# Feed-forward stage of a two-layer block: scales folded into the activations, maxima taken after a transpose, and both outer convolution taps on VectorE

## Chip, cores and metric

The kernel runs on all 8 cores of one Trainium2 chip, each with 4 of the 32 sequences and a copy of the weights. The time is the device time of the slowest core, in microseconds.

## What is computed

x is [32, 256, 256]; a context of 77 rows goes with each sequence. The block is: x += attention(norm(x), ctx); x += feed-forward(norm(x)); x += attention; x += mixture of 16 experts and a shared one. The change touches the feed-forward:

```
def act_quant(x):
    scale = 127.0 / clip(max(abs(x), -1), 1e-05)          # one scale for each token
    return clip(round(x * scale), -128, 127) / scale
def weight_quant(w):
    scale = 1.0 / clip(mean(abs(w)), 1e-05)
    return clip(round(w * scale), -1, 1) / scale          # -1, 0 or 1, over the scale
h = act_quant(x) @ weight_quant(w1).T                     # 256 -> 1024
h = depthwise_conv1d(h, conv_w, pad 1, kernel 3) + conv_b # over the 256 positions
h = silu(h)
y = act_quant(h) @ weight_quant(w2).T                     # 1024 -> 256
```

## The kernel before

A core's 1024 tokens are two streams of 512 (two sequences each, T = 4 tiles of 128 tokens). Both streams run the same list of steps (`front_steps`, then `expert_steps`): norm, attention 0, feed-forward, attention 1, then 17 experts. Each engine has one in-order queue. `merge` puts the two streams' pieces into it, one piece (the instructions between two `yield`s) for each digit of that engine's string in `TURNS`; the strings are an order written out in advance, so an instruction that waits holds up all that stands behind it, of both streams. Waits are semaphores: `bank_full` and `bank_free` for the four PSUM banks A to D (512 fp32 columns) that each stream has, and named ones.

The feed-forward of a stream goes like this. `quant` finds the largest magnitude of each token (`am1`) on VectorE, rounds to integers by adding and subtracting a large number, and writes them as bf16 (`qx`, L1172). TensorE transposes them into bank A; ScalarE copies them out (`qxT`). Step `abc` spreads the token scales over all partitions by TensorE (L672) and ScalarE (`dq_b`). Then 8 blocks `ffh` m of 128 hidden channels, with channels on partitions and 512 tokens along the row:

- TensorE: two bf16 matmuls of 512 columns into bank A or B by turns (L685).
- VectorE, `dequant`: bank times `dq_b` into `hd`, a tile with a zero column at both ends of each sequence (L969); the bank is free.
- ScalarE, `conv_taps`: `hid` = middle tap and bias (L796), `tap` = left tap (L801).
- GpSimd: `hid` += `tap` (L1353).
- VectorE, `conv_right`: `hid` += right tap (L975).
- ScalarE, `ff_tanh` (L806); VectorE, `silu2`: `hid` = (tanh + 1) x `hid` (L981).

After that `magnitudes` reduces blocks 0 to 5 and then the rest over the strided dimension on VectorE (L989), TensorE transposes the result into bank C (`mx`, L693), and VectorE reduces it to a value for each token (`am2`, L1200). `sbc` spreads 127 / `am2` as before; `q2` multiplies (VectorE L1219 for even blocks, GpSimd L1358 for odd ones) and rounds (VectorE L1226); `w2` is the second product, added to x.

Elsewhere, TensorE does attention with fp32 matmuls (L598, L611, L625, L579) and the experts as three fp32r passes over hi and lo halves (L737, L751); a hi half is a ScalarE copy to fp32r, a lo half a VectorE subtraction (L1250, L1256). The expert weights are split into `w_hi` and `w_lo`, three slots for each stream, from the second attention on (`split`). GpSimd writes the ternary feed-forward weights during the first attention (L1317).

## Time and profile before

| | |
|---|---|
| median of 3 runs | 413.47 us (399.86 to 416.41) |
| the profiled execution | 401.55 us |
| its span on core 3, the slowest | 399.8 us (cores 394.0 to 399.8) |
| busy on that core | TensorE 336.4, VectorE 281.6, GpSimd 194.5, ScalarE 182.5 us |
| mean granted TensorE clock | 0.910 of full |

The span is the time from the first to the last instruction of a core; the time of an execution is a little longer. Busy times of engines overlap. Clock figures are shares of the full TensorE clock, so 1.0 is 2.4 GHz and 0.5 is 1.2 GHz, and a stretch in between has had both. In the rows PE is TensorE, PEld its weight load, DVE VectorE, ACT ScalarE, POOL GpSimd. `arena` is the scratch that holds `hid`, `hd`, `tap`, `qx` and others.

### The profile page before, as it was taken

How to read it: one execution, taken by the hardware profiler on the slowest of the kernel's cores; microseconds unless marked ns; L12 is line 12 of the kernel's file. 1: busy time of each engine (PE TensorE's matmuls, PEld its weight loads, DVE VectorE, ACT ScalarE, POOL GpSimd, SP SyncE). 2: the span in 40 equal slices, each digit the busy share in tenths (PEclk: the TensorE clock that was granted, in tenths of full speed). 3: DMA queues.
4: the chain of work that ended last, by engine and by line, in shares of the span. 5: the costliest groups of instructions: out<-in, count | busy, mean ns of one | idle time of the engine just before them, and what ended most of it. 6: DMA issues, size and time to landing. Idle time of an engine off the chain costs nothing.

```text
span 399.8 us, 5229 instructions; the slowest of 8 cores (394.0 to 399.8 us)
## 1 busy us (share of the span) xinstructions
PE 336.4 (84%) x1880; PEld 268.6 (67%) x1880; DVE 281.6 (70%) x532; ACT 182.5 (46%) x311; POOL 194.5 (49%) x146
## 2 busy tenths in 40 slices
PE   2889999993412456969999999999999999999995
PEld 2646888771201134448688888888888888888885
DVE  3429988868999989896687874675476566656653
ACT  1265264567544335242656544534353353545330
POOL 1565169224424722760560201535576668567582
PEclk9999999987565658787999989989999999999999
DMA  7973000600000001100211303151546643546003
GB/s 201 291 74 112 0 2 0 212 26 1 2 0 0 0 0 16 17 1 0 18 16 35 124 2 102 48 171 40 178 149 177 195 163 64 187 145 185 0 2 105
DMA packets 33445, 30.59 MB, mean 77 GB/s; under 512 B 22354, under 2 KB 25452, under 8 KB 33420
## 3 DMA queue, kind: packets, MB, share of 16 engines
q1 hardware_dynamic: 31620, 27.32, 24.7%
q10 hardware_dynamic: 1800, 2.94, 2.5%
q8 instruction: 15, 0.25, 0.3%
q14 instruction: 10, 0.08, 0.1%
HBM read 28.51 MB, written 1.74 MB: 76 GB/s over the span
## 4 chain that ended last, share of the span: by engine, by line
PE 65%; DVE 22%; POOL 3%; ACT 3%; issue 3%; DMA 2%; ACTq 0%; DVEq 0%; POOLq 0%
PE bank_A L737 11%; PE bank_B L737 11%; PE bank_C L751 6%; PE bank_D L751 6%; PE bank_D L625 6%; PE bank_B L651 4%; PE bank_C L611 3%; PE bank_B L598 3%; PE bank_A L598 3%; PE bank_D L579 2%; DVE arena L1120 2%; DVE mx L1114 2%; DMA att_w<-in_att_w 2%; DVE arena L1219 2%; PE bank_C L579 2%
## 5 line engine op out<-in xcount | busy, mean ns | idle before, releaser
L1373 POOL TENSOR_TENSOR u_lo<-arena,u_hi 128x512 fp32r<-128x512 f32 x34 | 49.0, 1449 | 30.3 <-ACT u_hi L922 30.2
L1250 DVE TENSOR_TENSOR w_lo<-raw_w,w_hi 128x768 fp32r<-128x768 f32 x34 | 44.2, 1305 | 26.9 <-ACT w_hi L896 26.8
L1367 POOL TENSOR_TENSOR arena<-arena 128x512 f32<-128x512 f32 x32 | 44.3, 1395 | 36.0 <-DVE arena L1266 36.0
L922 ACT ACTIVATE u_hi<-arena 128x512 fp32r<-128x512 f32 x34 | 21.3, 631 | 67.5 <-DVE arena L1278 67.4
L625 PEld LDWEIGHTS bank_D<-vals,arena 128*128 128x128 f32 (+1 forms) x320 | 40.5, 197 | 2.8 <-ACT arena L771 1.4
L771 ACT ACTIVATE arena<-bank_C 128x512 f32<-128x512 f32 (+1 forms) x48 | 24.8, 523 | 36.6 <-PE bank_C L611 36.5
L625 PE MATMUL bank_D<-vals,arena 128*128 128x51 f32 (+3 forms) x320 | 40.9, 273 | 0.7 <-ACT arena L771 0.7
L1353 POOL TENSOR_TENSOR arena<-arena 128x512 f32<-128x512 f32 x16 | 22.8, 1425 | 38.1 <-ACT arena L801 38.1
L1278 DVE SCALAR_TENSOR_TENSOR arena<-arena,bank_B 128x512 f32<-128x512 f32 x34 | 23.3, 685 | 25.5 <-POOL arena L1367 20.5
L1301 POOL TENSOR_TENSOR rstd<-var_eps,neg_half 128x4 f32<-128x4 f32 x8 | 8.6, 1073 | 60.9 <-DVE var_eps L959 60.9
L1266 DVE SCALAR_TENSOR_TENSOR arena<-arena,bank_A 128x512 f32<-128x512 f32 x34 | 23.0, 680 | 9.2 <-ACT arena L913 9.2
L611 PE MATMUL bank_C<-ident,arena 128*128 128x128 f32 (+1 forms) x160 | 27.1, 289 | 2.5 <-ACT arena L788 2.4
L611 PEld LDWEIGHTS bank_C<-ident,arena 128*128 128x128 f32 (+1 forms) x160 | 20.3, 149 | 12.6 <-ACT arena L788 4.8
L896 ACT ACTIVATE w_hi<-raw_w 128x768 fp32r<-128x768 f32 x34 | 28.0, 834 | 1.3 <-PE bank_D L751 1.2
L737 PE MATMUL bank_B<-xmT_hi,w_hi 128*128 128x512 f32 x68 | 27.8, 408 | 0.0
L737 PE MATMUL bank_A<-xmT_hi,w_hi 128*128 128x512 f32 x68 | 27.5, 404 | 0.0
L737 PE MATMUL bank_A<-xmT_lo,w_hi 128*128 128x512 f32 x68 | 27.5, 404 | 0.0
L737 PE MATMUL bank_A<-xmT_hi,w_lo 128*128 128x512 f32 x68 | 27.4, 402 | 0.0
L737 PE MATMUL bank_B<-xmT_hi,w_lo 128*128 128x512 f32 x68 | 27.3, 401 | 0.0
L737 PE MATMUL bank_B<-xmT_lo,w_hi 128*128 128x512 f32 x68 | 27.2, 401 | 0.0
L913 ACT ACTIVATE arena<-bank_A 128x512 f32<-128x512 f32 x34 | 19.5, 592 | 13.8 <-PE bank_A L737 13.7
L788 ACT ACTIVATE arena<-arena 128x924 f32<-128x924 f32 (+1 forms) x32 | 21.9, 713 | 6.0 <-DVE arena L1120 5.8
(165 smaller groups left out, 885.3 us busy)
## 6 DMA issues: line engine op xcount, KB each, us to landing
raw_w<-in_moe_w SPq DMA_DIRECT2D x34, 384.0 KB, 4.9
arena<-comb_rows SPq DMA_DIRECT2D x16, 512.0 KB, 5.0
raw_w<-in_ff_w ACTq DMA_DIRECT2D x4, 512.0 KB, 7.0
att_w<-in_att_w SPq DMA_DIRECT2D x6, 256.0 KB, 5.4
xin<-in_x SPq DMA_DIRECT2D x4, 256.0 KB, 7.3
out<-xr SPq DMA_DIRECT2D x4, 256.0 KB, 2.3
v_rows_scratch<-v_keys SPq DMA_DIRECT2D x4, 154.0 KB
v_rows<-v_rows_scratch SPq DMA_DIRECT2D x8, 72.0 KB, 2.8
```

The source lines that it names most:

```text
L598: mm = nc.tensor.matmul(bank[b][:, (lo - h0) * CTX:(hi - h0) * CTX], st.qT[:, o, t * P:(t + 1) * P], st.kblk[:, seq, o, lo - 8 * o:hi - 8 ...
L611: mm = nc.tensor.transpose(bank["C"][0:n, j * P:(j + 1) * P], st.prob[:, t % 2, r:r + n], ident[:])
L625: mm = nc.tensor.matmul(bank["D"][:, lo * VW:(hi + 1) * VW], st.probT[0:n, i, :], st.vals[0:n, t // (T // NB), c, 0:hi - lo + 1, :].rearra ...
L737: mm = nc.tensor.matmul(bank[b][:], w[:, k, :], x[:, k, :], start=j == 0, stop=j == 3 * KD - 1)
L751: mm = nc.tensor.matmul(st.yb[t // 2][:, t % 2 * D:(t % 2 + 1) * D], u[:, n % 2, t * P:(t + 1) * P], st.w2(w, n), start=n == 0 and j == 0 ...
L771: return nc.scalar.activation(out, src, func, **kw).then_inc(st.bank_free[b], 1)
L896: nc.scalar.activation(st.w_hi[:, n % SPLIT_SLOTS, :], st.raw[:, n % RAW_SLOTS, :], ACT.Copy).then_inc(st.hi_ready, 1)
L1250: nc.vector.tensor_tensor(st.w_lo[:, n % SPLIT_SLOTS, :], st.raw[:, n % RAW_SLOTS, :], st.w_hi[:, n % SPLIT_SLOTS, :].bitcast(F32), ALU.su ...
L1266: nc.vector.scalar_tensor_tensor(out=st.m_tanh[:, n % 2, :], in0=st.m_tanh[:, n % 2, :], scalar=1.0, in1=bank["A"][:], op0=ALU.add, op1=AL ...
L1278: nc.vector.scalar_tensor_tensor(out=st.m_t[:, n % 2, :], in0=st.m_tanh[:, n % 2, :], scalar=0.5, in1=bank["B"][:], op0=ALU.mult, op1=ALU. ...
L1367: nc.gpsimd.tensor_tensor(st.m_tanh[:, n % 2, :], st.m_tanh[:, n % 2, :], st.comb_b[:, c % 2, j, :], ALU.mult).then_inc(st.u_ready, 1)
L1373: nc.gpsimd.tensor_tensor(st.u_lo[:, n % 2, :], st.m_t[:, n % 2, :], st.u_hi[:, n % 2, :].bitcast(F32), ALU.subtract).then_inc(st.ulo_read ...
```

## The change

The scale of the quantised activations is multiplied in where they are rounded, so `xn` then holds round(x * s) * `dq1` in fp32. It is transposed in fp32 into banks A and B and split into `xsT_hi` and `xsT_lo` (fp32r; ScalarE, then VectorE). A block of the first product is then four matmuls in fp32r (two halves by two row blocks), its result needs no product with `dq_b`, and `abc`, `hd` and `tap` are gone. The first weights are kept as fp32r in the last stream's `w_hi`, so that stream's first split waits until both streams have read them.

ScalarE writes the middle tap with bias straight from the bank. VectorE adds the right and the left tap from the same bank, over 255 of the 256 positions of each sequence, and frees it. ScalarE's left tap and GpSimd's addition are gone. After the silu of block m, TensorE transposes the block's four token tiles into bank C or D (queued three blocks later, with matmul m + 3), and VectorE reduces that bank to `am_block`[:, :, m]; a last small reduction over the 8 blocks gives `am2`. All five strings of `TURNS` are new; in VectorE's, the first taps of stream 1 stand behind the silu of block 3 of stream 0 (its step `ffh` 5), where its first `dequant` stood behind that of block 7.

```diff
     steps += attention(0)
-    steps += [("lnf",), ("quant",), ("qx",), ("abc",)] + [("ffh", m) for m in range(KH + 2)]
+    steps += [("lnf",), ("quant",), ("xsT",)] + [("ffh", m) for m in range(KH + 3)]
     steps += [("mx",), ("sbc",)] + [("q2", m) for m in range(KH + 1)] + [("w2", 0), ("w2", 1)]
...
+        ff_w1 = streams[-1].w_hi[:].rearrange("p s n -> p (s n)")[:, 0:KD * HID].rearrange("p (k n) -> p k n", k=KD)
...
+                    elif what == "xsT":
+                        yield
+                        transposes(st, s, st.xn, st.xs_ready, 0)
...
+                    elif what == "ffh":
+                        m = s[1]
+                        if m < KH:
+                            yield
+                            b = "AB"[m % 2]
+                            if m == 0:
+                                pe.wait_ge(ternary_ready, FF_PIECES)
+
+                                both_read(st, "AB", ("xsT",))
+                            claim(st, b, s)
                             for k in range(KD):
...
-                        for k in range(KD):
-                            mm = nc.tensor.matmul(bank[b][:], ff_w1[:, k, m * P:(m + 1) * P], st.qxT[:, k, :],
-                                                  start=k == 0, stop=k == KD - 1)
-                        mm.then_inc(bank_full[b], 1)
...
+                                for x in (st.xsT_hi, st.xsT_lo):
+                                    mm = nc.tensor.matmul(bank[b][:], ff_w1[:, k, m * P:(m + 1) * P], x[:, k, :],
+                                                          start=k == 0 and x is st.xsT_hi, stop=k == KD - 1 and x is st.xsT_lo)
+                            mm.then_inc(bank_full[b], 1)
+                        if m - 3 in range(KH):
+                            yield
+                            n = m - 3
+                            b = "CD"[n % 2]
+                            pe.wait_ge(st.s_ready, n + 1)
+                            claim(st, b, ("mx", n))
+                            for t in range(T):
+                                mm = nc.tensor.transpose(bank[b][:, t * P:(t + 1) * P], st.hid[:, n, t * P:(t + 1) * P], ident[:])
+                            mm.then_inc(bank_full[b], 1)
...
+                h = st.bank[b][:].rearrange("p (b n) -> p b n", b=NB)
+                act.wait_ge(st.bank_full[b], st.filled(b, ("ffh", m)))
+                nc.scalar.activation(st.hid[:, m, :].rearrange("p (b n) -> p b n", b=NB), h, ACT.Identity,
+                                     bias=conv_b[:, m:m + 1], scale=conv_w[:, m, 1:2]).then_inc(st.taps_ready, 1)
+
+            def ff_tanh(st, m):
+                b = "AB"[m % 2]
                 act.wait_ge(st.bank_free[b], st.emptied(b, ("ffh", m)))
...
-                    act.wait_ge(st.left_added, m)
-                nc.scalar.activation(st.tap[:].rearrange("p (b n) -> p b n", b=NB), st.hd[:, m % 2, :, 0:S], ACT.Copy,
-                                     scale=conv_w[:, m, 0:1]).then_inc(st.c_ready, 1)
-
-            def ff_tanh(st, m):
-                act.wait_ge(st.conv_ready, m + 1)
+                if m >= 2:
+                    act.wait_ge(st.s_ready, m - 1)
...
+                    elif what == "xsT":
+                        yield
+                        for k, b in enumerate("AB"):
+                            act.wait_ge(st.bank_full[b], st.filled(b, s))
+                            nc.scalar.activation(st.xsT_hi[:, k, :], bank[b][:], ACT.Copy).then_inc(st.xhi_ready, 1)
...
-                            yield from conv_taps(st, m)
+                            conv_taps(st, m)
...
+                        if n == 0 and st is streams[-1]:
+
+                            for other in streams:
+                                act.wait_ge(other.taps_ready, KH)
...
 
-            def dequant(st, m):
+            def conv_sides(st, m):
                 b = "AB"[m % 2]
-                if m == 0:
-                    dve.wait_ge(st.bank_free["B"], st.emptied("B", ("abc",)))
-                if m >= 2:
-
-                    dve.wait_ge(st.conv_ready, m - 1)
-                dve.wait_ge(st.bank_full[b], st.filled(b, ("ffh", m)))
-                nc.vector.tensor_tensor(st.hd[:, m % 2, :, 1:S + 1], st.bank[b][:].rearrange("p (b n) -> p b n", b=NB),
-                                        st.dq_b[:].rearrange("p (b n) -> p b n", b=NB), ALU.mult).then_inc(st.bank_free[b], 1)
-
-            def conv_right(st, m):
                 h = st.hid[:, m, :].rearrange("p (b n) -> p b n", b=NB)
-                dve.wait_ge(st.left_added, m + 1)
-                nc.vector.scalar_tensor_tensor(out=h, in0=st.hd[:, m % 2, :, 2:S + 2], scalar=conv_w[:, m, 2:3], in1=h,
-                                               op0=ALU.mult, op1=ALU.add).then_inc(st.conv_ready, 1)
+                x = st.bank[b][:].rearrange("p (b n) -> p b n", b=NB)
+                dve.wait_ge(st.taps_ready, m + 1)
+                right = st.links.mark(nc.vector.scalar_tensor_tensor(out=h[:, :, 0:S - 1], in0=x[:, :, 1:S], scalar=conv_w[:, m, 2:3],
+                                                                     in1=h[:, :, 0:S - 1], op0=ALU.mult, op1=ALU.add))
+                yield
+                st.links.wait(right)
+                nc.vector.scalar_tensor_tensor(out=h[:, :, 1:S], in0=x[:, :, 0:S - 1], scalar=conv_w[:, m, 0:1], in1=h[:, :, 1:S],
+                                               op0=ALU.mult, op1=ALU.add).then_inc(st.bank_free[b], 1)
 
             def silu2(st, m):
...
-            def magnitudes(st, blocks, out):
-
-                dve.wait_ge(st.s_ready, min(blocks.stop, KH))
-                if blocks.start:
-                    dve.wait_ge(st.r_ready, 1)
-                nc.vector.tensor_reduce(out, st.hid[:, blocks, :].rearrange("p m n -> p n m"), AX, ALU.max,
-                                        apply_absolute_value=True).then_inc(st.r_ready, 1)
+            def magnitudes(st, m):
+
+                b = "CD"[m % 2]
+                dve.wait_ge(st.bank_full[b], st.filled(b, ("mx", m)))
+                nc.vector.tensor_reduce(st.am_block[:, :, m], st.bank[b][:].rearrange("p (t n) -> p t n", t=T), AX, ALU.max,
+                                        apply_absolute_value=True).then_inc(st.bank_free[b], 1)
...
-                            nc.vector.tensor_scalar(st.qx[:, t, :], st.xn[:, t, :], -ROUND, 127.0, ALU.add, ALU.min).then_inc(st.qx_ready, 1)
...
+                            nc.vector.tensor_scalar(st.xn[:, t, :], st.xn[:, t, :], -ROUND, st.dq1[:, t:t + 1], ALU.add, ALU.mult).then_inc(st.xs_ready, 1)
+                    elif what == "xsT":
+                        yield
+                        for k, b in enumerate("AB"):
+                            dve.wait_ge(st.xhi_ready, k + 1)
+                            nc.vector.tensor_tensor(st.xsT_lo[:, k, :], bank[b][:], st.xsT_hi[:, k, :].bitcast(F32), ALU.subtract).then_inc(bank_free[b], 1)
...
-                            dequant(st, m)
-                        if 0 <= m - 2 < KH:
+                            yield from conv_sides(st, m)
+                        if m - 2 in range(KH):
                             yield
                             silu2(st, m - 2)
-                        if m - 3 == MAX_FIRST - 1:
+                        if m - 3 in range(KH):
                             yield
-                            magnitudes(st, slice(0, MAX_FIRST), st.hid[:, KH, :])
-                        if 0 <= m - 1 < KH:
-                            yield
-                            conv_right(st, m - 1)
+                            magnitudes(st, m - 3)
                     elif what == "mx":
...
+
+                        for b, m in (("C", KH - 2), ("D", KH - 1)):
+                            dve.wait_ge(bank_free[b], st.emptied(b, ("mx", m)))
+                        st.links.mark(nc.vector.tensor_reduce(st.am2[:], st.am_block[:], AX, ALU.max))
...
-                            w = ff_w1[:].rearrange("p k n -> p (k n)") if i - 1 < FF_PIECES // 2 else ff_w2[:].rearrange("p m n -> p (m n)")
+                            w = ff_w1.rearrange("p k n -> p (k n)") if i - 1 < FF_PIECES // 2 else ff_w2[:].rearrange("p m n -> p (m n)")
```

## Rows read from the trace of the kernel before

**Rows 1.** Busy time of each engine, the page's first part

```profile
PE 336.4 (84%) x1880; PEld 268.6 (67%) x1880; DVE 281.6 (70%) x532; ACT 182.5 (46%) x311; POOL 194.5 (49%) x146
```

**Rows 2.** Busy us by stretch: TensorE, its loads, VectorE, ScalarE, GpSimd, clock, DMA

```profile
84.00:108.00 24.00, 12.21 (x67) 8.10 (x66) 21.06 (x45) 17.20 (x27) 11.76 (x9) 0.75 0.00 1
108.00:125.00 17.00, 3.77 (x15) 1.41 (x14) 16.51 (x17) 8.28 (x13) 5.55 (x5) 0.60 0.00 1
...
168.00:185.00 17.00, 13.76 (x62) 9.86 (x61) 15.63 (x28) 6.38 (x11) 6.03 (x4) 0.80 0.00 0
...
200.00:400.00 200.00, 194.62 (x1156) 168.68 (x1154) 126.08 (x225) 88.58 (x149) 103.57 (x75) 0.98 0.34 104
```

**Rows 3.** The chain that ended last, 80 to 200 us: start, length

```profile
160.51 3.75 PE bank_D L579 x4
...
196.79 1.96 PE bank_D L579 x4
```

**Rows 4.** VectorE's groups, 84 to 185 us: busy, mean ns, idle before

```profile
L989 DVE TENSOR_REDUCE arena<-arena 128x512 f32<-128x3072 f32 (+1 forms) x4 | 14.7, 3668 | 0.0
L975 DVE SCALAR_TENSOR_TENSOR arena<-arena,conv_w 128x512 f32<-128x512 f32 x16 | 13.1, 824 | 1.3 <-POOL arena L1353 1.3
L981 DVE SCALAR_TENSOR_TENSOR arena<-arena 128x512 f32<-128x512 f32 x16 | 12.7, 801 | 0.8 <-ACT arena L806 0.7
L1226 DVE TENSOR_SCALAR arena<-arena 128x512 bf16<-128x512 f32 x16 | 11.5, 751 | 0.0
...
L969 DVE TENSOR_TENSOR arena<-bank_A,arena 128x512 f32<-128x512 f32 x8 | 5.5, 688 | 3.3 <-PE bank_A L685 3.2
...
L1200 DVE TENSOR_REDUCE am<-bank_C 128x4 f32<-128x512 f32 x2 | 1.4, 686 | 0.8 <-PE bank_C L693 0.8
```

**Rows 5.** Single lines of VectorE: minimum, median, maximum in ns

```profile
L975 DVE SCALAR_TENSOR_TENSOR arena<-arena,conv_w x16: 658/744/1761, 87.9 to 161.2; 128x512 f32<-128x512 f32 x16
...
L981 DVE SCALAR_TENSOR_TENSOR arena<-arena x16: 659/682/1759, 89.4 to 163.0; 128x512 f32<-128x512 f32 x16
...
L969 DVE TENSOR_TENSOR arena<-bank_A,arena x8: 675/692/693, 84.2 to 143.8; 128x512 f32<-128x512 f32 x8
...
L1226 DVE TENSOR_SCALAR arena<-arena x16: 408/421/1485, 132.7 to 182.1; 128x512 bf16<-128x512 f32 x16
```

**Rows 6.** Timeline of VectorE, 168.5 to 170 us: start, length

```profile
168.54 0.64 DVE L1120 TENSOR_TENSOR arena<-bank_A,mx 128x462 f32<-128x462 f32 x1
169.09 0.63 DVE L1114 TENSOR_REDUCE mx<-bank_B 128x6 f32<-128x462 f32 x1
169.76 0.64 DVE L1120 TENSOR_TENSOR arena<-bank_B,mx 128x462 f32<-128x462 f32 x1
```

**Rows 7.** Groups over the whole span

```profile
L1353 POOL TENSOR_TENSOR arena<-arena 128x512 f32<-128x512 f32 x16 | 22.8, 1425 | 38.1 <-ACT arena L801 38.1
...
L801 ACT ACTIVATE arena<-arena,conv_w 128x512 f32<-128x512 f32 x16 | 11.4, 710 | 0.8 <-POOL arena L1353 0.8
...
L1167 DVE TENSOR_SCALAR xn<-xn,inv 128x256 f32<-128x256 f32 x8 | 2.3, 348 | 0.0
...
L1172 DVE TENSOR_SCALAR arena<-xn 128x256 bf16<-128x256 f32 x8 | 1.8, 285 | 0.0
...
L1256 DVE TENSOR_TENSOR xmT_lo<-bank_A,xmT_hi 128x512 fp32r<-128x512 f32 x2 | 1.4, 687 | 0.6 <-ACT xmT_hi L901 0.6
```

**Rows 8.** Timeline of TensorE in three places: start, length

```profile
264.29 0.63 PE L737 MATMUL bank_B<-xmT_hi,w_lo 128*128 128x512 f32 x1
264.72 0.63 PE L737 MATMUL bank_B<-xmT_lo,w_hi 128*128 128x512 f32 x1
...
304.22 0.39 PE L737 MATMUL bank_A<-xmT_hi,w_hi 128*128 128x512 f32 x1
304.45 0.39 PE L737 MATMUL bank_A<-xmT_hi,w_lo 128*128 128x512 f32 x1
...
124.50 1.11 PE L693 MATMUL bank_C<-ident,arena 128*128 128x128 f32 x4 [11.63 <-DVE arena L989]
125.40 1.06 PE L685 MATMUL bank_A<-arena,ff_w 128*128 128x512 bf16 x2
```

142 lines of the change are left out of this document (42 added, 100 removed).

## The prediction

> **What bounds the kernel now.** I read the totals first: TensorE is busy 84% of the span and VectorE 70% [rows 1]. That average hides two halves, so I cut the span into stretches [rows 2]. From 200 us to the end TensorE is busy 194.62 of 200 us: there the expert stage runs at TensorE's own pace, and nothing of this change is in it. In the feed-forward stage it is the other way round. Between 84 and 108 us VectorE is busy 21.06 of 24 us, between 108 and 125 us 16.51 of 17, between 168 and 185 us 15.63 of 17, while TensorE has 12.21, 3.77 and 13.76. Its granted clock follows: 0.75, 0.60 and 0.80 in these stretches, a mixture of the 1.2 and 2.4 GHz levels, against 0.98 later. So VectorE is the bound from about 84 to 185 us, and the kernel ends earlier by just as much as VectorE lets TensorE's full stretch begin earlier. The chain of waits agrees: up to 157 us it runs from one VectorE instruction to the next, and then through attention matmuls of the next layer at the low level (four query matmuls in 3.75 us at 160.51 us, 1.96 us for the same four of the other stream at 196.79 us) [rows 3]. What VectorE waited for in the stage is little: the eight dequantising reads of bank A (L969) had 3.3 us of idle time before them in all [rows 4].
>
> **The change part by part, on VectorE.** There are 16 hidden blocks to a core (8 for each of two streams).
> Convolution: each block loses a dequantising product (L969, 688 ns) and a right tap (L975, 13.1 us in 16), together 11.0 + 13.1 = 24.1 us [rows 4]. It gets two taps, each a scalar_tensor_tensor with one operand in PSUM and a scalar per channel. No row has just this form. Below stands the one without a scalar per channel, L981, median 682 ns; above it the mean of L975, 824 ns; the nearest is the median of L975, 744 ns, which has that scalar [rows 4, 5]. That is 32 x 0.744 = 23.8 us (21.8 to 26.4): a change of -0.3 (-2.3 to +2.3).
> The Trainium skill, "VectorE: DVE Perf Modes", in its section on the TRN2 errata, gives a PSUM source 120 cycles of fixed cost and an SBUF source 58, at 0.96 GHz; by that the 16 reads moved from SBUF to PSUM and the 16 maxima would cost 32 x 0.065 = 2.1 us more, an estimate from the page. Here the PSUM read of L969 has a median of 692 ns and L981, all in SBUF, 682 ns [rows 5], so the trace does not bear out that difference; with it the sum below would end at 394.3.
> Order within a block: the left tap waits for the right one, which writes the same tile. A dependent instruction starts 0.67 us after its predecessor (169.09 to 169.76 us), an independent one 0.55 us after one of the same length (168.54 to 169.09) [rows 6]: 0.12 us more. In the new turns half of the pairs have the other stream's work between them; I take 8 x 0.12 = +1.0 (0 to 1.9).
> Maxima: four reductions over SBUF (L989, 14.7 us) and two of bank C (L1200, 1.4 us) go. Sixteen reductions of a bank come, each the same shape as L1200, 686 ns: 11.0 us [rows 4]. That is -5.1. Two reductions of 32 columns finish it; they lie between nothing and 686 ns, and nearer the small end: +0.4 (0 to 1.4).
> Scales: the quantised activations are multiplied by their scale in the last rounding step and written in four bytes instead of two: 8 x (348 - 285) ns = +0.5 [rows 7]. Their transposes are split into two fp32r halves, so four subtractions like L1256 come, 4 x 0.687 = +2.75. The memsets and the bf16 identity go; I count them as nothing.
> GpSimd: its 16 additions (L1353, 22.8 us) go [rows 7]. A VectorE instruction with both operands in SBUF shows medians of 744 and 682 ns but maxima of 1761 and 1759, while the PSUM read L969 never took more than 693 [rows 5]. The excess over the medians is 13.1 - 16 x 0.744 = 1.2 us for L975 and 12.7 - 16 x 0.682 = 1.8 us for L981. The rounding L1226 has 11.5 - 16 x 0.421 = 4.8 us, but GpSimd's own scaling beside it stays, so I take a third, 1.6. Together -4.6 (-3.0 to -7.8). The Trainium skill, "SBUF — State Buffer", section "Who interferes with whom", says that a VectorE instruction with two SBUF inputs contends with a GpSimd one that reads SBUF, and one with a single SBUF input does not; the trace agrees, and by that rule the new taps are safe from what GpSimd still does.
> Sum for VectorE: -0.3 + 1.0 - 5.1 + 0.4 + 0.5 + 2.75 - 4.6 = -5.3 us, of which all is on the path as long as VectorE is.
>
> **On the other engines.** ScalarE loses the left tap (L801, 16 x 710 ns) and two readouts, and gets four splits; with 17.20 of 24 us busy in the first stretch and 8.28 of 17 in the second [rows 2] it hides them. GpSimd also writes one of the two ternary weights as fp32r instead of bf16, ahead of the stage and off its path: nothing. The store of these weights in the last stream's w_hi makes that stream's first expert split wait for both feed-forwards; the split stands in its second attention, after both, so nothing, unless the new turns move it.
> TensorE: each block gets four fp32r matmuls for two bf16 ones, and four transposes. A 512-column fp32r matmul follows the last after 0.43 us at the low level (264.29 to 264.72 us) and 0.23 us at the high one (304.22 to 304.45); four transposes at the low level hold TensorE for 0.90 us (124.50 to 125.40 us) [rows 8]. So a block costs 4 x 0.43 + 0.90 = 2.6 us low, and about 4 x 0.23 + 0.45 = 1.4 us high. VectorE needs per block two taps, a silu and a maximum, 2 x 0.744 + 0.682 + 0.686 = 2.9 us. TensorE therefore stays just under VectorE even at the low level, and the added 16 x 1.4 = 22 us less what it replaces go into idle time (it is idle 13.2 of 17 us in the second stretch). If that cover were gone, they would come at full price.
> Clock: TensorE gets much more to do in this stage. Between 108 and 125 us, where it was mostly idle, the granted clock had fallen to 0.60, and between 168 and 185 us, where it mostly worked, it was 0.80 [rows 2]. What a higher clock can give is the low-level part of the pieces on the chain. At the high level the 12.21 us of the first stretch would be about 9.2, the 13.76 us of the last about 11.0, and the query matmuls would save 3.75 - 1.96 = 1.8 [rows 3]: 3.0 + 2.7 + 1.8 = 7.5 us at most, nothing at least. I take 4, since only part of these matmuls end a wait.
> Turns: the five orders are written anew. Stream 1 follows stream 0 more closely (its feed-forward starts when stream 0 is at block 5, before at block 7). I count that as zero, and it is the widest unknown.
>
> **Sum.** The profiled execution took 401.55 us, with a span of 399.8. 401.55 - 5.3 - 4 = 392.2 us, so 392, 2.4% less. The median of the runs shown, 413.47, is 3.0% above that execution and the lowest of them, 399.86, 0.4% below; the ratio is what I stand by, and a median drawn like that one would be about 404. A measurement of this kernel tells some 2% from no change.
>
> **Rivals.**
> *The clock comes back in full.* If the stage keeps TensorE busy enough, the whole 7.5 us are had, and with GpSimd's excess at its upper end (3.2 more) the time is 401.55 - 5.3 - 7.5 - 3.2 = 385.5. For it: VectorE's 2.9 us a block against 2.6 us of low-level TensorE work leave hardly an idle microsecond. Against: TensorE still waits in order for the silus.
> *Bank hand-offs take the gain.* Before, a bank was free after one 0.69 us read. Now it is held through ScalarE's tap (about 0.69), two VectorE taps (1.4 to 1.5) and their turns in the queue, and the refill behind it takes 3 x 0.43 + 0.63 = 1.9 us instead of 1.06 at the low level [rows 8]. TensorE also has the transposes of block m-3 queued between matmuls, and waits there for silu. The round is 1.9 + 0.7 + 1.5 + 0.2 = 4.3 us for a bank, 2.15 a block with two banks, below 2.9; so it should stay hidden. If VectorE still idles 0.6 us at each block, 16 x 0.6 = 9.6 us cancel the forecast and the time stays at about 402, with the turns as likely a cause as the banks.
> *Slower.* The same mechanism, where the matmuls of a block stand behind a transpose that waits for a silu which VectorE has queued behind the other stream's taps: then the fill (1.9), ScalarE's tap (0.7) and a part of the taps lie bare at each block. Its price is up to 1.9 + 0.7 - 1.3 (silu and maximum as cover) = 1.3 us, and 16 x 1.3 = 21 us minus 9.3 gives 413. From 16 x 1.1 us on it decides for slower by over 2%. Against it: 3.3 us idle before L969's eight, with a fill that was shorter.
> *It does not do what it says:* if the shorter VectorE work only meets another wait (ScalarE's queue has shifted as well), the time is 401 and the profile shows VectorE's gaps grown by 5 us.
>
> **How the numbers follow.** Forecast (387 to 398) 0.42; clock in full (381 to 387) 0.13; hand-offs or turns cancel it (398 to 409) 0.26; slower (above 409) 0.16; not as said, 0.03. Faster by over 2% is below 393.5: three quarters of the forecast's chance and all of the clock's, 0.44; within 2%, 0.40; slower 0.16. The range 381 to 409 leaves 0.16 above and a little below; it takes in the bounds of the taps, of GpSimd's excess and of the clock.
>
> **What would show it.** Right: taps on VectorE of 0.68 to 0.76 us with no maximum above 0.8; sixteen bank reductions of 0.69; VectorE's total down by some 5 us; fp32r matmuls of the stage 0.23 us apart for the greater part and a clock above 0.8 from 108 to 150 us; TensorE's full stretch starting some 9 us earlier. Wrong: VectorE waiting for ScalarE's tap at each block, TensorE waiting for silus at the transposes with a clock still at 0.6, or taps of 0.82 and more. The step that I trust least is the turns counted at zero.

## The result, and the profile after

The changed kernel took 411.93 us (median of 408.24, 414.29, 409.57 and 414.55); the kernel before took 407.34 beside it. The ratio, changed over before, is 1.026 with a 95% interval of 1.016 to 1.037: slower by 2.6%, with the time outside my range and on the other side of no change; whether it is over 2% the interval leaves open. The ratio is not that of the two medians, as two disturbed executions of the kernel before (413.47 and 416.41 us) and one of the changed kernel are not in it. The profiled execution took 408.24 us, against 401.55 before.

The cores come first, because they are not alike any more. Span and mean granted clock of each core of the changed kernel:

```profile
core 0: 406.2 us, clock 0.893
core 1: 406.4 us, clock 0.894
core 2: 396.4 us, clock 0.951
core 3: 398.4 us, clock 0.960
core 4: 398.0 us, clock 0.961
core 5: 397.3 us, clock 0.943
core 6: 406.2 us, clock 0.896
core 7: 406.0 us, clock 0.892
```

Cores 2 to 5 end where those of the kernel before ended (394.0 to 399.8 us); two pairs, 0 with 1 and 6 with 7, end 8 to 10 us later, and the kernel's time is that of its slowest core. So two questions have to be answered apart: what holds back the pairs, and why the other cores gained nothing.

The pairs first. Busy time by stretch on core 1; the columns are those of [rows 2], with the granted clock third from the end:

```profile
40.00:60.00 20.00, 20.00 (x117) 17.32 (x117) 12.91 (x27) 7.70 (x14) 11.48 (x8) 0.76 0.31 70
60.00:80.00 20.00, 20.00 (x121) 17.28 (x120) 12.20 (x25) 8.37 (x16) 13.76 (x6) 0.81 0.00 0
108.00:125.00 17.00, 12.40 (x51) 9.50 (x52) 16.24 (x34) 9.84 (x16) 0.00 (x0) 0.69 0.01 1
...
200.00:400.00 200.00, 197.21 (x1185) 170.36 (x1184) 121.59 (x230) 92.55 (x159) 101.48 (x77) 1.00 0.40 99
```

From 60 to 80 us TensorE is busy all the time and its granted clock is 0.81, neither of the two levels that I had counted with, so a clock between 0.5 and 1.0 need not be a mixture of those two. In 5 us slices it goes no higher than 0.81 from about 35 to 190 us on these four cores. The durations agree: the fastest 512-column matmuls of the feed-forward take 432 ns on core 1 and 387 on core 3. The Trainium skill, "TensorE: Matmul & The Clock Gate", has in its part on the clock gate a peak-current limiter that takes the whole die to 13/16 of 2.4 GHz, 1.95 GHz, once three of its cores run dense matmuls. 13/16 is 0.8125, and the traces agree on the level.
Core 3, without that limit, in the stretches of [rows 2] and the two between them:

```profile
84.00:108.00 24.00, 16.04 (x70) 11.88 (x68) 19.71 (x52) 10.71 (x19) 1.21 (x2) 0.86 0.00 0
108.00:125.00 17.00, 10.47 (x51) 7.76 (x52) 16.89 (x28) 9.79 (x16) 0.00 (x0) 0.89 0.00 1
125.00:150.00 25.00, 15.94 (x68) 10.74 (x68) 24.73 (x44) 7.59 (x12) 6.09 (x4) 0.77 0.00 1
150.00:168.00 18.00, 15.03 (x76) 9.80 (x73) 10.15 (x29) 5.47 (x11) 9.01 (x9) 0.95 0.31 63
168.00:185.00 17.00, 12.34 (x57) 7.77 (x58) 14.25 (x25) 2.52 (x4) 7.68 (x5) 0.80 0.06 23
200.00:400.00 200.00, 191.75 (x1160) 166.82 (x1158) 120.78 (x225) 87.08 (x149) 97.11 (x73) 0.99 0.34 102
```

From 108 to 125 us TensorE works 10.47 us where it had 3.77, and the clock is 0.89 where it was 0.60: that part of the forecast came. From 125 to 150 us it is 0.77, up from 0.57 but below the 0.8 that I had named, and cores 2 and 5, also without the limit, have only 0.65 and 0.64 there. VectorE is still full from 108 to 150 us, but from 150 to 168 us it is busy only 10.15 of 18 us.

VectorE's groups on core 3, 84 to 195 us, as in [rows 4] (busy us, mean ns, idle time before):

```profile
L968 DVE SCALAR_TENSOR_TENSOR arena<-arena 128x512 f32<-128x512 f32 x16 | 11.9, 747 | 0.0
L1204 DVE TENSOR_SCALAR arena<-arena 128x512 bf16<-128x512 f32 x16 | 9.0, 597 | 0.0
...
L962 DVE SCALAR_TENSOR_TENSOR arena<-bank_B,conv_w,arena 128x510 f32<-128x510 f32 x8 | 5.9, 742 | 0.1
L962 DVE SCALAR_TENSOR_TENSOR arena<-bank_A,conv_w,arena 128x510 f32<-128x510 f32 x8 | 5.9, 741 | 0.1
L958 DVE SCALAR_TENSOR_TENSOR arena<-bank_A,conv_w,arena 128x510 f32<-128x510 f32 x8 | 5.9, 739 | 0.0
L958 DVE SCALAR_TENSOR_TENSOR arena<-bank_B,conv_w,arena 128x510 f32<-128x510 f32 x8 | 5.9, 739 | 0.0
L975 DVE TENSOR_REDUCE am_block<-bank_D 128x4 f32<-128x512 f32 x8 | 5.5, 684 | 0.0
L975 DVE TENSOR_REDUCE am_block<-bank_C 128x4 f32<-128x512 f32 x8 | 5.4, 686 | 0.1
...
L1179 DVE TENSOR_REDUCE am<-am_block 128x4 f32<-128x32 f32 x2 | 0.4, 186 | 0.2
```

The 32 taps took 23.6 us (my estimate 23.8), the 16 reductions of a bank 10.9 (11.0), the last two 0.4 (0.4). The taps also show the price of the order within a block:

```profile
96.31 0.74 DVE L958 SCALAR_TENSOR_TENSOR arena<-bank_A,conv_w,arena 128x510 f32<-128x510 f32 x1
97.08 0.75 DVE L962 SCALAR_TENSOR_TENSOR arena<-bank_A,conv_w,arena 128x510 f32<-128x510 f32 x1
97.75 0.74 DVE L958 SCALAR_TENSOR_TENSOR arena<-bank_B,conv_w,arena 128x510 f32<-128x510 f32 x1
```

A left tap right behind the right tap of its block starts 0.77 us after it, an independent tap 0.67 us. Six of the 16 pairs on core 3 stand so, about 0.7 us in all.

Over the whole span VectorE's busy time on core 3 fell from 281.6 to 264.3 us, 17 us where I had 5.3. Most of the surplus lies elsewhere: the operations that my sum named changed by -5.2 us (taps -0.5, maxima -4.8, scales +0.6, subtractions +2.8, silus -0.8, roundings -2.5), while 4.7 us came off the weight splits, nearly all of them in the expert stage, which runs at TensorE's pace, and the rest off small operations before, in and behind the stage. So the price of each new operation was right, VectorE has as much off its hands in the stage as I forecast, and the kernel is slower.

What TensorE waited for on core 3 between 84 and 195 us (us in total, times, longest):

```profile
PE bank_C L683 <- DVE arena L968: 8.0, 3, 3.4
PE bank_A L696 <- DVE arena L1204: 5.2, 6, 1.9
PE bank_D L683 <- DVE arena L968: 3.1, 1, 3.1
```

TensorE waits at the new transposes (L683) for VectorE's silu (L968), the mechanism of my slower rival. But the 11.63 us that TensorE waited before the old transposes of the maxima (the bracket in [rows 8]) have gone, so one wait is exchanged for another.

One number helps to read the rest. I cut a core's span into slices of 5 us and summed TensorE's busy time times its granted clock, its *work* in us at full clock. On core 3 the work rises from 316.8 to 332.4 us, its idle time from 85 to 200 us falls from 45.8 to 31.5, what the lowered clock costs (busy time times what is missing to 1.00) falls from 19.6 to 11.8, and its idle time before 85 us rises from 12.5 to 16.1 (and behind 200 us from 5.1 to 6.6). The added work, 15.6 us, takes up nearly all that the other terms give back. On cores 0, 1, 6 and 7 the lowered clock costs 34 us.

### The profile page after: what moved, and what is told of

Read it like the earlier page. It is cut to its first block, busy times and chain, and to the rows that moved or that the text cites. A ratio compares the mean times of both kernels' runs of the same rounds, so it can differ in the third digit from the quotient of the medians.

```text
span 406.4 us, 5365 instructions; the slowest of 8 cores (396.4 to 406.4 us)
## 1 busy us (share of the span) xinstructions
PE 361.3 (89%) x1952; PEld 291.4 (72%) x1952; DVE 260.7 (64%) x543; ACT 170.0 (42%) x295; POOL 166.2 (41%) x130
## 4 chain that ended last, share of the span: by engine, by line
PE 61%; DVE 22%; POOL 5%; ACT 5%; issue 4%; DMA 2%; ACTq 0%; DVEq 0%; POOLq 0%
PE bank_A L727 8%; PE bank_B L727 8%; PE bank_D L619 8%; PE bank_C L605 5%; PE bank_C L741 4%; PE bank_D L741 4%; PE bank_A L592 4%; PE bank_B L592 4%; PE bank_B L645 4%; POOL arena L1340 2%; DVE arena L962 2%; DVE arena L958 2%; DMA att_w<-in_att_w 2%; POOL u_lo L1346 2%; PE bank_D L573 2%
## 5 line engine op out<-in xcount | busy, mean ns | idle before, releaser
L1340 POOL TENSOR_TENSOR arena<-arena 128x512 f32<-128x512 f32 x32 | 43.0, 1357 | 34.7 <-DVE arena L1244 33.4
L1228 DVE TENSOR_TENSOR w_lo<-raw_w,w_hi 128x768 fp32r<-128x768 f32 x34 | 38.7, 1144 | 28.6 <-ACT w_hi L888 28.4
L1346 POOL TENSOR_TENSOR u_lo<-arena,u_hi 128x512 fp32r<-128x512 f32 x34 | 46.8, 1388 | 22.8 <-ACT u_hi L914 22.8
L619 PEld LDWEIGHTS bank_D<-vals,arena 128*128 128x128 f32 (+1 forms) x320 | 43.1, 210 | 2.0 <-issue 0.9
L619 PE MATMUL bank_D<-vals,arena 128*128 128x51 f32 (+3 forms) x320 | 43.0, 285 | 0.0
L605 PEld LDWEIGHTS bank_C<-ident,arena 128*128 128x128 f32 (+1 forms) x160 | 21.3, 151 | 12.1 <-issue 5.4
L778 ACT ACTIVATE arena<-arena 128x924 f32<-128x924 f32 (+1 forms) x32 | 21.9, 711 | 15.8 <-DVE arena L1103 15.8
L592 PE MATMUL bank_B<-arena 128*128 128x308 f32 (+2 forms) x64 | 24.5, 491 | 3.9 <-DVE arena L1103 3.9
L605 PE MATMUL bank_C<-ident,arena 128*128 128x128 f32 (+1 forms) x160 | 27.1, 296 | 0.8 <-ACT arena L778 0.7
L592 PE MATMUL bank_A<-arena 128*128 128x308 f32 (+2 forms) x64 | 24.7, 499 | 2.8 <-ACT arena L761 1.9
L727 PE MATMUL bank_B<-xmT_hi,w_hi 128*128 128x512 f32 x68 | 26.7, 393 | 0.1
L727 PE MATMUL bank_A<-xmT_lo,w_hi 128*128 128x512 f32 x68 | 26.5, 390 | 0.0
L727 PE MATMUL bank_B<-xmT_lo,w_hi 128*128 128x512 f32 x68 | 26.5, 389 | 0.0
L1097 DVE TENSOR_REDUCE mx<-bank_A 128x6 f32<-128x462 f32 (+1 forms) x24 | 13.7, 573 | 19.9 <-PE bank_A L592 19.9
```

The costliest lines, as they stand in the source:

```text
L592: mm = nc.tensor.matmul(bank[b][:, (lo - h0) * CTX:(hi - h0) * CTX], st.qT[:, o, t * P:(t + 1) * P], st.kblk[:, seq, o, lo - 8 * o:hi - 8 ...
L605: mm = nc.tensor.transpose(bank["C"][0:n, j * P:(j + 1) * P], st.prob[:, t % 2, r:r + n], ident[:])
L619: mm = nc.tensor.matmul(bank["D"][:, lo * VW:(hi + 1) * VW], st.probT[0:n, i, :], st.vals[0:n, t // (T // NB), c, 0:hi - lo + 1, :].rearra ...
L727: mm = nc.tensor.matmul(bank[b][:], w[:, k, :], x[:, k, :], start=j == 0, stop=j == 3 * KD - 1)
L778: nc.scalar.activation(part, part, ACT.Exp, scale=HD ** -0.5).then_inc(st.p_ready, 1)
L1228: nc.vector.tensor_tensor(st.w_lo[:, n % SPLIT_SLOTS, :], st.raw[:, n % RAW_SLOTS, :], st.w_hi[:, n % SPLIT_SLOTS, :].bitcast(F32), ALU.su ...
```

## Experiments

The orders of the two kernels are the interleavings of stream 0 and stream 1 on each engine, one string of digits an engine. The theories: **A**, the new orders cost what the new code gains; **B**, TensorE's added work is paid in full, as its idle time consists of waits that stay; **C**, the 0.81 level on pairs of cores makes the 2.6%. To part code from orders I wrote one list scheduler, which takes the durations of the two traces, and let it order both codes, once with stream 1 as far behind stream 0 as the kernel before has it (old lag), once as close as the changed kernel has it (new lag).

**Changed code, old lag.** Only the five strings differ from the changed kernel, as in this line and its four companions:

```
-    "pool": "0011010001000000001000000111100111101000010101001010101010010011001010101101011011011110110010110110"
-            "1000011100010001111",
+    "pool": "0101010100000000001000000011110111100010000001001011010110101100101101101011011010101101011010111010010",
```

> The changed kernel with only its five order strings written anew, by a list scheduler that works with the durations of the traces and keeps to the stagger of the two streams in the kernel before (stream 0 well ahead in the second attention). Theory A, the new orders ate the gain (they let stream 0 start its feed-forward 10 us later): 388 to 394, 0.970 to 0.985 of before. Theory B, TensorE's work grew by some 16 us and is paid for in whatever order: 398 to 406. Theory C, the changed code makes more cores hold a granted clock of 0.81 between 35 and 190 us: clock near 0.89 and spans near 406 on half the cores or more, in this order as in the other.

Measured: ratio 0.9935 [0.990, 0.997], from executions of 397.04, 397.52 and 400.17 us without the 0.81 level. Seven others had it, four on one pair of cores and three on all four of a die; five of the seven took 409.7 to 411.6 us. Only one execution of each version has a trace; in the others I read the level off the mean clock of a core, here 0.87 to 0.89, and lower in the two slowest, for 0.93 to 0.95. Theory A's 388 to 394 us is missed, and 397 to 400 lies at the lower end of theory B's range. The middle core (the median over the cores of these three executions) ended at 394.3 us, that of the kernel before beside it at 397.1.

**Changed code, new lag.** The same, with strings made for the closer lag:

> The changed kernel, orders by the same scheduler, but kept to the stagger of the changed kernel (stream 1 close behind stream 0). Control for the scheduler in f1. Theory A: 4 to 8 us slower than f1, so about 396 to 400. Theory B: within 2 us of f1. Theory C: as f1, half the cores near 406.

Measured: 1.002 [1.000, 1.005], 399.4 to 403.3 us in eight executions; three of 417 to 420 us had a pair at 0.81. The 3.5 us more than with the old lag are just short of theory A's 4 to 8 and above theory B's 2.

**Code before, old lag.** The kernel before with the scheduler's strings:

> The kernel before with orders by the same scheduler at its own stagger: the control for what the scheduler itself does. All theories: within 1.5% of before. The difference f3 minus f1 is the change without its orders: theory A says 8 to 14 us, theory B 0 to 3 us or less than nothing. Theory C: all cores without the 0.81 level, like before's fast executions.

Measured: 1.015 [1.012, 1.017], 406.2 to 406.9 us in all four.

**Code before, new lag:**

> The kernel before with orders by the same scheduler kept to the stagger of the changed kernel. Theory A: 5 to 12 us slower than f3, since the close stagger leaves TensorE less attention to do beside VectorE's feed-forward work. Theory B: within 3 us of f3.

Measured: 416.09, 416.39, 431.71 and 432.32 us, no interval; the first two are 1.037 times the 401.2 of the kernel before. In the last two, cores 2 and 3 had a mean clock of 0.83 to 0.84 and ended at 428 to 431 us, the others at 408 to 415. So a slow pair also comes with the code before, and on a chip on which that code with its own order had none in 19 executions.

What follows from the four. With one scheduler for both codes and the old lag, the change takes 406.8 to 398: 8 to 9 us less, and my forecast for everything but the orders was 9.3. With the new lag it takes 416 to 402. So the new code is worth 2 to 3% under this rule, and theory B's 0 to 3 us is refuted. By the middle core the old lag gives 402.2 to 394.3, 7.9 us. The agreement with 9.3 does not confirm its terms: between the traces of the two, on core 3, the lowered clock costs 2.8 us less (20.1 to 17.3), where I had 4, TensorE's idle time from 85 to 200 us falls by 17.3 (46.1 to 28.8) and its work rises by 12.7. The closer lag costs the changed code 3.5 us (0.9%) and the old one 9.5 us (2.3%). The scheduler's orders for the code before are worse than its own (1.015), so the one-rule comparison shows what the code is worth under that rule, and not more.

**The changed kernel again**, unaltered, on another run, and a third time on the run of the last four kernels:

> The changed kernel once more, unaltered, on another run of the chip. Its first profile had two pairs of cores whose granted clock never rose above 0.81 between 33 and 190 us, and four cores without that, whose spans (396 to 398 us) were those of the kernel before. Theory C (the 2.6% are this lower level on pairs of cores, and without it the change moves nothing): in executions without it 397 to 403 us and a ratio of 0.99 to 1.005; with it 407 to 415. Theory A (the new orders alone cost the 2.6%, on every core): 408 to 414 also in an execution in which all eight cores show 1.00.

> The changed kernel unaltered, for comparison on the same chip: 402 to 406, ratio 1.005 to 1.016, where no core shows 0.81.

Measured: 1.011 [1.006, 1.016], with 402.7 to 406.3 us in three executions in which no core showed the 0.81 level, and 410.20 us in a fourth, also without it (mean clocks 0.938 to 0.965), in which core 1 alone ended at 408.4; in the third comparison 402.35 and 405.89 us without it, 409.68 and 413.43 with it on a pair of cores. So without the level the changed kernel is still about 1% slower than before by its slowest core, and 1.5 to 2.5 us (0.4 to 0.6%) by its middle one (399.7 against 397.3, 398.6 against 397.1). The difference between 2.6% and 1.1%, taken on different chips and with intervals that meet at 1.016, is my estimate of what the level added. Neither theory holds alone: C said that without the level nothing is left, and 1% is; A said 408 to 414 without it, and one execution of six was there.

**Without the low half** (changed code, old lag; the low bits of the activations are missing from the hidden values):

```
-                                for x in (st.xsT_hi, st.xsT_lo):
-                                    mm = nc.tensor.matmul(bank[b][:], ff_w1[:, k, m * P:(m + 1) * P], x[:, k, :],
-                                                          start=k == 0 and x is st.xsT_hi, stop=k == KD - 1 and x is st.xsT_lo)
+                                mm = nc.tensor.matmul(bank[b][:], ff_w1[:, k, m * P:(m + 1) * P], st.xsT_hi[:, k, :],
+                                                      start=k == 0, stop=k == KD - 1)
```

> The changed code with its orders kept to the stagger of the kernel before, without the 32 matmuls of the low half of the activations (the low half is still written, so the hidden values lack their low bits). TensorE's work falls by 32 x 0.23 = 7.4 us at the high level. Theory B (what TensorE got is paid, since its idle time in this stage is made of waits that stay): 5 to 7 us less than the 398 of the same kernel with them, 391 to 393, ratio 0.975 to 0.98. My prediction's step (they go into idle time, VectorE is the bound): 397 to 399, ratio 0.99 to 1.00. Theory C adds: if it is the amount of TensorE's work in the feed-forward that calls the 0.81 level up, it shows in fewer executions than 7 of 10.

Measured: 395.83 us, ratio 0.987 [0.982, 0.993], against 0.9935 with them: about 2.5 us (0.6%) for 7.4 us of TensorE work, or 3.7 us by the middle core (390.6 for 394.3), between the two expectations. VectorE's idle time before the convolution taps explains most of it: on each of the eight cores it falls, from 2.3 to 3.5 us with the low half to 0.3 to 1.0 without, as the tap waits for ScalarE's middle tap and that for the bank. The two kernels ran on different chips and their intervals touch, so that a third to a half of the added work is paid is likely, not shown. No core showed 0.81 in four executions.

**Without the left taps** (changed code, old lag, with all matmuls; the left neighbour is missing from the convolution, and the right tap now frees the bank):

```
-                right = st.links.mark(nc.vector.scalar_tensor_tensor(out=h[:, :, 0:S - 1], in0=x[:, :, 1:S], scalar=conv_w[:, m, 2:3],
-                                                                     in1=h[:, :, 0:S - 1], op0=ALU.mult, op1=ALU.add))
+                nc.vector.scalar_tensor_tensor(out=h[:, :, 0:S - 1], in0=x[:, :, 1:S], scalar=conv_w[:, m, 2:3],
+                                               in1=h[:, :, 0:S - 1], op0=ALU.mult, op1=ALU.add).then_inc(st.bank_free[b], 1)
                 yield
-                st.links.wait(right)
-                nc.vector.scalar_tensor_tensor(out=h[:, :, 1:S], in0=x[:, :, 0:S - 1], scalar=conv_w[:, m, 0:1], in1=h[:, :, 1:S],
-                                               op0=ALU.mult, op1=ALU.add).then_inc(st.bank_free[b], 1)
```

> The same kernel with all matmuls, but without the sixteen left taps on VectorE (the left neighbour is missing from the convolution). VectorE loses 16 x 0.69 = 11 us. If VectorE is the bound of the stage, as the prediction has it: 11 us less plus the dependence, 386 to 388, ratio 0.965. If TensorE's work and waits bind it as well after the change: 3 to 6 us less, 392 to 395, ratio 0.98 to 0.985.

Measured: 393.56 us, 0.980 [0.975, 0.986]: 1.3% or 5 us less for 11 us of VectorE work, or 7 us by the middle core (387.3 for 394.3). After the change VectorE is no longer the bound alone; half to two thirds of what it saves arrives.

**Every matmul of the first product twice** (code before, old lag; the second overwrites the first, so the result is the same):

```
-                        for k in range(KD):
+                        for rep in range(2):
+                            for k in range(KD):
```

> The code before with the orders of the same rule and stagger (406.8 us), and each of its 32 feed-forward matmul pairs issued twice, the second overwriting the first, so that the result is the same. TensorE gets 32 more bf16 matmuls of 512 columns, 7 to 14 us of work at its two levels, in the stage where it was idle 46 us. By the prediction's step (added TensorE work goes into idle time while VectorE is the bound): 405 to 408, perhaps less if the granted clock rises. If each bank's fill is on VectorE's path (theory B): up to 16 x 0.45 = 7 us more, 411 to 414. If it is TensorE's activity here that calls the 0.81 level up, pairs of cores with 0.81 show in some executions, which they did in none of four of the kernel without the doubling.

Measured: 410.72 us, 1.024 [1.018, 1.030], against 1.015 without the doubling: 3.7 us for 7 to 14 us of added work, or 2.9 us by the middle core. So also in the code before, where TensorE stood idle for 46 us of the stage, added TensorE work is not free. No core showed 0.81, but nor did any execution of the changed kernel on this chip, so this says nothing of what calls the level up.

**Changed code, old lag, again**, on one chip with the changed kernel and the two splices below:

> The changed code with the orders kept to the stagger of the kernel before, once more (0.9935 on another run, 397 to 400 where all cores show a clock of 1.00 early, 410 and more where a pair of cores shows 0.81). Theory A: on the same chip as the changed kernel with its own orders it is 6 to 8 us faster than that, 396 to 400 against 402 to 406. If the difference between the two was one of chips, both lie within 2 us of each other. The 0.81 level on pairs of cores: if it belongs to this code, it shows here in some of the executions too; if to that chip, in none.

Measured: 411.69 us, 1.026 [1.024, 1.028]. In three of the four executions two pairs of cores were at 0.81 and in one a single pair (core 2 of the profiled one below), and the other cores ended at 391 to 398 us. Stretches of core 2, columns as above:

```profile
100.00:160.00 60.00, 38.60 (x169) 27.56 (x168) 53.04 (x102) 20.61 (x34) 14.11 (x11) 0.77 0.06 6
170.00:200.00 30.00, 29.07 (x154) 22.08 (x154) 22.06 (x50) 12.73 (x25) 10.98 (x10) 0.81 0.20 38
200.00:300.00 100.00, 98.62 (x529) 85.94 (x529) 60.67 (x144) 44.33 (x78) 25.40 (x22) 0.79 0.26 72
```

Here the level lies mostly behind the feed-forward, from about 160 to 320 us, and costs 15 us. The expectation of 396 to 400 is missed: this version is faster than the kernel before only where the level stays away, and its cores without the level end as on the other chip (middle one 394.3).

**The changed kernel's own order until stream 0's second layernorm, then the other schedule:**

```
-    "pool": "0011010001000000001000000111100111101000010101001010101010010011001010101101011011011110110010110110"
-            "1000011100010001111",
+    "pool": "0011010001000000001000000011110111100010000001001011010110101100101101101011011010101101011010111010010",
```

What an engine had issued up to there is left out of the rest; SyncE's order is the other schedule's throughout.

> Changed code; each engine follows the changed kernel's own order until stream 0 comes to its second layernorm (the end of its first attention), and from there the order of the other schedule, with what is already issued left out. The trace of the changed kernel showed TensorE idle for 2.6 us between 34 and 60 us, where it had no idle time with the other schedule, and the feed-forward starting 10 us later. If the cost of the new orders lies in the first attention: 401 to 404, close to the changed kernel. If it lies in the feed-forward and the second attention: 397 to 400. By the idle times of TensorE I expect half and half: +3.5 us from the first part, 400 to 402.

Measured: 409.18 and 408.2 us without the 0.81 level, 1.018 [1.015, 1.021]; two of 424 us had pairs at 0.81. Slower than either parent. The expectation of 400 to 402 is missed by 7 us. TensorE is idle 19 to 20 us before 85 us, against 11 to 14 with the other schedule throughout; the seam, where stream 1 is further on than the rest of the order expects, can have a part in it.

**The counterpart: the other schedule until there, then the changed kernel's own order:**

```
-    "pool": "0011010001000000001000000111100111101000010101001010101010010011001010101101011011011110110010110110"
-            "1000011100010001111",
+    "pool": "0101010100000000001000000111100111101000010101001010101010010011001010101101011011011110110010110110100",
```

SyncE's order is the changed kernel's own here.

> The counterpart: the other schedule until stream 0's second layernorm, from there the changed kernel's own order. If the cost lies in the first attention: 396 to 400. If it lies behind it: 401 to 405. Half and half: 400 to 402. The two pieces need not add up, since the own order from there on has stream 1 close behind stream 0, where the first part leaves it further back: then VectorE and TensorE wait for stream 1, and this one could be slower than either, 405 to 410.

Measured: 400.84 us, the median of eleven executions, 0.9975 [0.994, 1.001], without the 0.81 level in any. By core it says more than by its slowest:

```profile
core 0: 389.8 us, clock 0.942
core 1: 397.7 us, clock 0.935
core 2: 391.2 us, clock 0.960
core 3: 389.1 us, clock 0.950
core 4: 389.3 us, clock 0.958
core 5: 389.8 us, clock 0.946
core 6: 398.3 us, clock 0.935
core 7: 390.1 us, clock 0.955
```

The cores of the unaltered changed kernel on the same chip, for comparison:

```profile
core 0: 397.4 us, clock 0.947
core 1: 397.9 us, clock 0.965
core 2: 400.6 us, clock 0.952
core 3: 398.2 us, clock 0.960
```

Its cores 4 to 7 end at 398.8 to 404.1 us. In the splice five of eight cores end at 389 to 390 us and a sixth at 391. Over all executions the middle core of the splice ends at 391.1 us, that of the changed kernel (executions without the level) at 398.6 and that of the kernel before at 397.1. The exchange of the first part alone is worth 7.5 us, and the splice's middle core is 6 us ahead of the kernel before. The middle cores of the four combinations of first and second part (other schedule throughout 394.3, the changed kernel's own throughout 398.6, the first splice 405.6, this one 391.1) say two things. The own first part costs 7.5 us before its own rest and 11 us before the other; the own rest is better than the other by 3 to 7 us. So the first splice joined the two worse halves, and what the new orders cost against this schedule lies in the first attention and not in the feed-forward, where stream 1 follows more closely.

On core 3, min/median/max and first and last start of the first feed-forward and the first expert matmuls; the kernel before:

```profile
L685 PE MATMUL bank_A<-arena,ff_w x16: 377/498/634, 83.4 to 132.4; 128*128 128x512 bf16 x16
...
L737 PE MATMUL bank_A<-xmT_hi,w_hi x68: 390/392/776, 236.5 to 386.0; 128*128 128x512 f32 x68
```

the changed kernel, on the chip of the splice:

```profile
L673 PE MATMUL bank_A<-xsT_hi,w_hi x16: 389/474/776, 93.0 to 133.7; 128*128 128x512 f32 x16
...
L727 PE MATMUL bank_A<-xmT_hi,w_hi x68: 389/395/477, 244.8 to 386.0; 128*128 128x512 f32 x68
```

and the splice:

```profile
L673 PE MATMUL bank_A<-xsT_hi,w_hi x16: 389/467/776, 86.3 to 126.1; 128*128 128x512 f32 x16
...
L727 PE MATMUL bank_A<-xmT_hi,w_hi x68: 389/395/477, 235.7 to 376.9; 128*128 128x512 f32 x68
```

The expert stretch is 141.2 us long in both; it is only moved by 9.1 us, and 6.7 of them are there when the feed-forward begins. Against the kernel before, the changed one begins its feed-forward 9.6 us and its experts 8.3 us later on this core and ends at the same time, as its expert stretch is shorter by 8.3 us (149.5 before): more of the other stream's work lies ahead of it. From 20 to 64 us core 3 has, in the kernel before, the changed kernel and the splice:

```profile
20.00:64.00 44.00, 42.13 (x251) 31.75 (x251) 33.37 (x64) 23.76 (x44) 24.69 (x17) 1.00 0.27 43
```

```profile
20.00:64.00 44.00, 39.18 (x232) 28.89 (x230) 31.44 (x62) 21.80 (x40) 22.43 (x17) 1.00 0.28 45
```

```profile
20.00:64.00 44.00, 43.01 (x256) 32.67 (x256) 33.16 (x63) 22.51 (x40) 29.39 (x20) 1.00 0.35 61
```

Here TensorE is the bound, busy 43.01 of 44 us in the splice. The changed kernel's order loses 3.8 us of it against the splice and 3.0 against the kernel before. Up to 94 us it waits 2.4 us for ScalarE's exponentials (L605 for L778) and 1.9 for VectorE's normalised output (L633 for L1114); in the splice the two are 0.6 and 1.2. It also gives more of it to stream 1, so that stream 0's feed-forward starts late, and VectorE, which is full later, stands half empty ahead of it (4.05 us of work in the 10 from 74 to 84 us, in the splice 6.38, in the kernel before 6.79). The loss appears only in part where it is caused: of TensorE's idle time in the profile of the changed kernel, the splice has 2.5 us less before 85 us (13.6 for 16.1) and 5.0 less from 85 to 200 (26.5 for 31.5).

Why is the splice then not faster than 400 us? Cores 1 and 6 lose a stretch at the low level where the expert stage begins (core 1):

```profile
230.00:240.00 10.00, 9.30 (x70) 8.33 (x69) 6.59 (x24) 4.63 (x9) 1.22 (x2) 1.00 0.01 2
240.00:246.00 6.00, 6.00 (x20) 4.94 (x20) 4.11 (x26) 2.90 (x6) 1.21 (x2) 0.52 0.00 1
```

TensorE is busy throughout and yet at 0.52. The dip costs 3 us up to 246 and 2 more up to 260 (busy time times what is missing to 1.00), and core 1 was already 2.6 us late at its first feed-forward matmul (88.9 us for 86.3 on core 0). In ten of the eleven executions at least one of the eight cores ended at 397 us or later. I have no version that beats the kernel before with certainty: changed code with the old lag reaches 397 to 400 us where the 0.81 level stays away, the splice stays at 400 and never met the level.

## Why the prediction was wrong

*The bound.* Right for the kernel before: the stage was VectorE's. Wrong that it would stay so alone: with the left taps gone as well, half to two thirds of the saving arrived.

*VectorE's terms.* Taps: right (739 to 742 ns for my 744, no maximum above 750 ns). Maxima: right (684 and 686 ns for 686). Order within a block: right (six pairs at 0.77 for 0.67 us, some 0.7 for my 1.0). GpSimd's interference has an error in the sum: the 1.2 us of excess of the old right tap left with it in the convolution's -0.3 already, and -4.6 took them off again; without them the sum is -4.1. Of the other two terms, the silus gave 0.8 us for my 1.8 (their maximum is still 1747 ns) and the roundings 2.5 for my 1.6. That a VectorE instruction with a single SBUF input is safe from GpSimd was taken too widely: the rounding has one, and took up to 1485 ns before and 2501 after. For the taps the rows test it little, as GpSimd does nothing from 105 to 134 us on core 3, where most of them run. The named operations changed by -5.2 us in busy time, near my number by errors of both signs. The further 12 us of the whole span bought little: 4.7 are the weight splits of the expert stage (1305 to 1168 ns), of which it is not certain that GpSimd is the cause, as with the scheduler's orders the same splits took 1276 ns.

*"TensorE's added work goes into idle time."* Failed as stated. Its work rose by 16 us on core 3 (I had 22 less what it replaces), and its idle time from 85 to 200 us fell by 14; but 7 us of it less brought 2.5 to 3.7 us, and 7 to 14 more in the code before cost 2.9 to 3.7. A third to a half of what is added there seems to be paid. In the kernel with the old lag the reason shows: the next tap waits for its filled bank, about 2 us less without the low half. In the changed kernel itself VectorE stood idle before its taps for only 0.2 us in all on core 3, so what the added work costs there wasn't measured.

*Clock in the feed-forward.* Right in direction: 0.60 became 0.89 between 108 and 125 us on core 3, and the cost of the lowered clock fell by 8 us there, at the 7.5 that I had as the most. From 125 to 150 us it stayed at 0.77, and lower on cores 2 and 5. Under the scheduler's orders the fall was 2.8 us.

*The turns counted at zero.* This is the step that failed most, and the one that I trusted least. I looked only at how close stream 1 follows in the feed-forward. The new orders also begin otherwise, and in the first attention, which I had not costed at all, TensorE is the bound: against the splice they cost 7.5 us by the middle core of all executions (9 us between the two profiles) and 1.5 to 5 us by the slowest. Instead of starting its full stretch some 9 us earlier, TensorE started the experts 8.5 us later on core 3 of the profiled execution (245.0 for 236.5). The 9.3 that the rest of my sum gave came as 8 to 9 us when both codes were ordered by one rule. The splice measures the cost against the scheduler's first part and not against the kernel before's own; against that one the rows show the feed-forward 9.6 us late and TensorE 3.0 us short from 20 to 64 us.

*What I had no term for.* The 0.81 level. On four cores it turns no gain into 8 us of loss. Neither "bank hand-offs take the gain" nor "slower" described this: the transposes do wait for silus, 11 us in four waits, but they replace a wait of 11.6. That the time fell among the outcomes to which I had given 0.16 is no credit to that rival's mechanism.

*The sum.* On a typical core some -9, as forecast, and 7 to 9 for the first attention's order come to about nothing, as cores 2 to 5 show; that the two are so nearly equal is chance. The slowest core of eight is 1% over before without the 0.81 level, and 2.6% in the comparison that met it. What calls the level up is open. By mean clocks, it came in 7 of 10 executions of the changed code with the old lag on one chip and 4 of 4 on another, in 3 of 11 with the new lag, in 4 of 4, 0 of 4 and 2 of 4 of the changed kernel itself on three chips, in 2 of 4 of the first splice and 0 of 11 of the second. With the code before it came in 2 of 13 on one chip, 0 of 19 and 0 of 7 on two others, and in 2 of 4 with the new lag on the chip of the 19. So it isn't the new code's own, and it seems to depend on the chip and on the order; that TensorE's denser work is the cause was argued, not shown. Whether the order of one engine alone in the first attention is to blame wasn't tried, as the five orders fit only together.

## What to carry to other kernels

An order that is rewritten together with the code is a change of its own, over the whole kernel: cost it first in the stretch where another engine is the bound than the one that is relieved, by asking there which stream's work that engine does earlier. To tell code from order, put both codes under one ordering rule and compare the four; and splice the two orders to find the stretch. Read spans and granted clock core by core before any average, since eight cores end with the slowest, and a gain that six of them have is not in the time.

## What the runs showed of the hardware

- A granted clock of 0.81 that holds for 100 us and more on two neighbouring cores (0 and 1, 2 and 3, 4 and 5, 6 and 7) while the other pair of the die has 1.00 or nearly. With it a 512-column fp32r matmul takes 432 ns for 387. In the three traces that caught it (the changed kernel, its code with the old lag again, the first splice) a core ended 8 to 17 us later.
- VectorE's scalar_tensor_tensor with one operand in PSUM and a scalar per channel takes 740 ns for 510 columns, what it took in SBUF without disturbance (744); none of the 32 went over 750 ns, where those in SBUF had gone up to 1761. An operation right behind one that it depends on starts 0.77 us after it, an independent one 0.67.
- A reduction of 32 columns to 4 takes 186 ns, against 686 for 512 to 4.
- TensorE's clock can fall to 0.52 while it is busy 6.00 of 6 us, as at 240 us in the splice, so that a full engine is no proof of a full clock.
